# Two attention stages: float32 value products of paired heads in the column halves, done several key chunks at a time

## The chip, the core and the metric

One core of a Trainium2 chip runs the whole kernel as one program. Its engines work side by side, each through its own list of instructions in order, and meet only at semaphores: PE (TensorE, matrix products, writes to PSUM), DVE (VectorE), ACT (ScalarE), POOL (GpSimd) and SP (SyncE, which issues DMAs). The metric is the device time of one execution in microseconds. It is 3150.88 before the change, the median of three runs (3150.29 to 3154.43).

## What is computed

Four layers of a gated transformer; each adds a cross attention and a feed-forward step to x, of shape (2, 1024, 256) in float32, with a context of (2, 154, 256). The change touches two of the four attentions, L1 and L3. Both are a softmax attention of x over the context and itself; cut to what matters:

```python
# L3: 16 heads of 64
q, k, v = split_heads(xn @ Wq), split_heads(xn @ Wk), split_heads(xn @ Wv)   # xn: layernorm of x
mem = split_heads(ctx @ Wm)
k, v = concat([k, mem]), concat([v, mem])            # 1024 + 154 = 1178 keys
attn = softmax(q k^T * 64 ** -0.5)
x = x + tanh(g) * ((attn v) merged @ Wo + bo)
# L1: 4 heads of 64, same shape; q and k are normalised per head, and a mask hides some of the context's keys
```

## The kernel before

The stages run one after the other. The L1 attention (`l1_attention`, its products from about 428 to 720 us of the profile) and the L3 attention (`l3_attention`, 1614 to 2775 us) share the class `Attention` and the functions `attention_pe`, `attention_act`, `attention_dve`, `attention_pool` and `attention_sync`, one per engine.

The work is cut into units. A unit is one pair of heads for one batch element: 4 units in L1 and 16 in L3. `attention_units` writes the first unit and the last three out and puts the others of L3 in a loop of two units per turn. A unit has 40 slots. A slot n is one block of 512 queries, one head and one chunk of keys (ten chunks: eight of 128, then 78 and 76). Before, `n // 20` is the block, `(n // 10) % 2` the head and `n % 10` the chunk.

What a slot does: PE makes the scores with the keys on the partitions (`multiply_keys`, L2000 and L2001: two products of 512 columns into one of two score banks `st_bank`; the second adds the low parts of the split operands and minus the maximum). ACT takes the exponential into `pt` (L2047). PE multiplies the probabilities with the values (`multiply_values`, L1987) into `o_bank`, adding up over the ten chunks. The values have a 65th column of ones, so row 64 of the result is the total of the probabilities.

In L1 the value product is a plain float32 product, which PE carries out as two records in the profile. In L3 (`split=True`) it is three products of a reduced float32 type: ACT takes the exponential twice (L2046 gives the rounded `pt_hi`, L2047 the full value), DVE subtracts (L2157, `pt_lo`), and PE multiplies v with pt_hi, v_lo with pt_hi and v with pt_lo. The values lag four slots behind the keys in L3, and two in L1.

Other work of a unit rides in fixed slots (`side_slots`), in the same order on every engine that takes part, through two banks `side`:

- "q0" to "v4" (L3 alone): the projections of the next unit's queries, keys and values, kept by ACT and DVE as high and low parts;
- score tiles of the next unit with the queries on the partitions (`scores_pe`, L1934, 16 per unit from slot 8 in every second slot): three products into `s_bank`, the one buffer of three banks, of which DVE takes the largest per query (`largest`, L2127). Tile n+1 is made when the maximum of tile n is taken. "nA" and "nB" turn the maxima and put them into `q2`;
- "o0" to "o7": the output projection of the unit before, added to x by DVE (L2119).

After ten slots of a head `keep_group` copies `o_bank` to `out`. SP carries the row of totals out to 128 partitions, DVE inverts it (`invert_group`), SP carries it back through DRAM to 64 partitions, and POOL multiplies (`scale_group`, L2192). This happens four times per unit.

What sets the order: each engine goes through the slots in the order n = 0 to 39. On PE a slot is keys, side work, values. On DVE it is side work, the maximum, then the subtraction of the slot. On ACT it is the exponentials and then the copies of side work.

Of the kernel before, what the change touches and what calls it, by code (L numbers as in the profile page):

```python
# [5 lines left out]

# [1766 lines left out]
class Attention:  # L1773
# [4 lines left out]
    def __init__(self, nc, sb, psum, sem, projected, gate, split=False, out_t=None):  # L1778
        self.gate, self.split = gate, split
        self.lag = 4 if split else 2  # L1780
        self.slots_together = 1 if split else 2
        self.pt_slots = 5 if split else 4
        self.exp_slots = 4
        self.prepares = 8 if split else 7
# [45 lines left out]
    def last(self, unit):  # L1830
        done, read = self.uses_before(unit)
        return Uses(["nB", *FIRST_OUT, *LAST_OUT, *OWN_FIRST], done, read, len(self.first_order), unit * 16 + 16)

    def epilogue(self, unit):
        done, read = self.uses_before(unit)
        return Uses(["tr", "ts", *OWN_LAST], done + 13, read, len(self.first_order) + 13, 0)


class Projection:


# [12 lines left out]
def attention_prepare(pool, chip, a):  # L1854
# [20 lines left out]
def number(unit, g):  # L1875

    return unit * GROUPS + (g + 1)


def side_pe(pe, chip, a, uses, name, unit, u, project):  # L1880
# [5 lines left out]
    if name[0] == "n":  # L1886
        h = "AB".index(name[1])
        pe.wait_ge(a.maxed, uses.maxima + (8 if h == 0 else 0))
        ins = pe.transpose(bank[0:8, 0:P], a.maxima[:, h * 8:h * 8 + 8], chip.ident[:])
    elif name == "tr":  # L1890
        pe.wait_ge(a.o_kept, number(unit, GROUPS - 1) + 1)
        for n in range(BLOCK // P):
            ins = pe.matmul(bank[:, n:n + 1], a.out[HEAD:HEAD + 1, 1, n * P:(n + 1) * P], chip.ones[HEAD:HEAD + 1, 0:1], start=True, stop=True)
    elif name == "ts":
        pe.wait_ge(a.diagonal_made, 1)
        ins = pe.matmul(bank[:], chip.ones[:], a.diagonal[:], start=True, stop=True)
    elif name[0] == "o":
        t = int(name[1])
        if t == 0:
            pe.wait_ge(a.ot_done, number(unit, -3) + 3)  # L1900
            project.w_out_ready(pe, unit, u)
        if t == 4:
            pe.wait_ge(a.ot_done, number(unit, -1) + 3)
        ins = pe.matmul(bank[:, 0:D], a.out_t[:, 1 - u, t * P:(t + 1) * P], project.w_out(unit), start=True, stop=True)
    elif name[0] == "e":
        t = int(name[1])
        if t % 4 == 0:
            pe.wait_ge(a.ot_done, number(unit, 1 if t == 0 else 2) + 3)
            if t == 4:
                pe.wait_ge(a.side_read[uses.bank("ts")], uses.read_with("ts"))  # L1910
            project.w_out_ready(pe, unit + 1, 1 - u)
# [6 lines left out]
def scores_pe(pe, a, unit, u, n, mask, uses, project):  # L1918
# [1350 lines left out]
```

## Time and profile before

| | us |
|---|---|
| median of three runs | 3150.88 |
| span of the profiled execution | 3153.9 |
| PE busy | 2847.3 (90%) |
| DVE busy | 1901.6 (60%) |
| ACT busy | 1430.5 (45%) |
| POOL busy | 581.9 (18%) |

The span runs from the first to the last instruction of one profiled execution. A busy share is a mean over stages with different limits, so what is read below are stretches of the two attentions. Records of PE overlap, as a product's end lies behind the start of the next: the pace of PE is read from start to start.

### The profile page before, as it was taken

Reading aid. Unit: us, or ns where it says so; the run is one execution under the profiler, and the core shown is the slowest. Engines: PE = TensorE matmul, PEld = TensorE weight load, DVE = VectorE, ACT = ScalarE, POOL = GpSimd, SP = SyncE. Lnnn points to the kernel's source line nnn. Section 1 sums busy time; section 2 is a strip of 40 time slices with the busy share of each in tenths; the row PEclk is TensorE's granted clock in tenths of the full one; section 3 lists DMA queues with packets and bytes.
Section 4 is the critical chain, followed back from the end, with each engine's and each line's share of the span. In section 5 each row is a group of like instructions: output and inputs, shape, how many; then the busy total and the mean of one; then the engine's idle time right before and its main releaser. Section 6 shows DMA issues by size and latency. Waiting matters only on the chain. (4 is left out here: it accounts for less than half of the span.)

```text
span 3153.9 us, 46493 instructions
## 1 busy us (share of the span) xinstructions
PE 2847.3 (90%) x14008; PEld 2140.0 (68%) x14009; DVE 1901.6 (60%) x3606; ACT 1430.5 (45%) x2987; POOL 581.9 (18%) x653
## 2 busy tenths in 40 slices
PE   6796869996998889999779999999999999979997
PEld 4696545555887678999647767666666777646665
DVE  4413555526555444344568888888888888764443
ACT  1232544431211114444347777677677777821111
POOL 0132110001443110000100000000000000006776
PEclk8698879995999789999889999999999999979999
DMA  1343011002322011000011111111111011024655
GB/s 41 104 143 120 1 33 22 24 9 94 105 91 97 16 33 36 14 27 0 11 29 32 27 28 30 24 30 24 34 31 32 22 32 24 11 69 133 162 145 122
DMA packets 152524, 162.28 MB, mean 51 GB/s; under 512 B 41234, under 2 KB 121974, under 8 KB 152118
## 3 DMA queue, kind: packets, MB, share of 16 engines
q1 hardware_dynamic: 114678, 102.40, 12.1%
q0 software_dynamic: 21280, 34.11, 4.7%
q10 hardware_dynamic: 16416, 24.12, 2.3%
q8 instruction: 51, 0.84, 0.1%
q14 instruction: 99, 0.81, 0.1%
HBM read 114.16 MB, written 27.51 MB: 45 GB/s over the span
## 5 line engine op out<-in xcount | busy, mean ns | idle before, releaser
L2046 ACT ACTIVATE l3a_pt_hi<-l3a_banks 128x512 fp32r<-128x512 f32 (+2 forms) x640 | 382.3, 597 | 302.1 <-PE l3a_banks L1987 249.2
L2157 DVE TENSOR_TENSOR l3a_pt_lo<-l3a_pt,l3a_pt_hi 128x512 fp32r<-128x512 f32 (+2 forms) x640 | 469.1, 741 | 65.2 <-ACT l3a_pt L2047 60.5
L2047 ACT ACTIVATE l3a_pt<-l3a_banks 128x512 f32<-128x512 f32 (+2 forms) x640 | 378.1, 591 | 0.0
L2127 DVE TENSOR_REDUCE l3a_maxima<-l3a_banks 128x1 f32<-128x1178 f32 x256 | 351.1, 1374 | 3.5 <-PE l3a_banks L1934 3.3
L1987 PE MATMUL l3a_banks<-l3a_pt_hi,l3a_v 128*65 128x512 f32 (+2 forms) x640 | 287.1, 449 | 5.6 <-DVE l3a_pt_lo L2157 3.2
L2192 POOL TENSOR_TENSOR l3a_out_t<-l3a_out,l3a_shared 64x512 f32<-64x512 f32 x64 | 86.6, 1353 | 1092.1 <-DMA l3a_shared<-l3a_inverse 1092.1
L2000 PE MATMUL l3a_banks<-l3a_q,l3a_k 128*128 128x512 f32 (+2 forms) x640 | 253.6, 396 | 9.8 <-ACT l3a_pt L2047 8.3
L2001 PE MATMUL l3a_banks<-l3a_q,l3a_k 72*128 72x512 f32 (+5 forms) x640 | 253.0, 395 | 0.0
L1987 PE MATMUL l3a_banks<-l3a_pt_hi,l3a_v_lo 128*65 128x512 f32 (+2 forms) x640 | 252.2, 394 | 0.0
L1987 PE MATMUL l3a_banks<-l3a_pt_lo,l3a_v 128*65 128x512 f32 (+2 forms) x640 | 252.1, 394 | 0.0
L1934 PE MATMUL l3a_banks<-l3a_k,l3a_q 128*128 128x512 f32 (+1 forms) x768 | 208.3, 380 | 7.4 <-DVE l3a_maxima L2127 7.4
L1934 PEld LDWEIGHTS l3a_banks<-l3a_k,l3a_q 128*128 128x128 f32 x768 | 142.1, 191 | 41.6 <-DVE l3a_maxima L2127 14.1
L2000 PEld LDWEIGHTS l3a_banks<-l3a_q,l3a_k 128*128 128x128 f32 (+2 forms) x640 | 115.5, 180 | 73.4 <-ACT l3a_pt L2047 10.7
L1610 ACT ACTIVATE l2f_hidden_hi<-l2f_p_h,l2f_b_pair 128x512 fp32r<-128x512 f32 x128 | 89.3, 697 | 150.3 <-PE l2f_p_h L1563 140.0
L2941 POOL DMA_INDIRECT out_dram<-l3f_y_rows,l3f_token_index x96 | 147.8, 1539 | 40.9 <-issue 28.2
L1662 DVE TENSOR_TENSOR l2f_hidden_lo<-l2f_hidden,l2f_hidden_hi 128x512 fp32r<-128x512 f32 x128 | 88.6, 692 | 107.6 <-ACT l2f_hidden L1611 107.6
L1987 PE MATMUL l1a_banks<-l1a_pt,l1a_v 128*65 128x512 f32 (+2 forms) x320 | 151.6, 596 | 1.7 <-ACT l1a_out L2061 1.7
L1002 PE MATMUL l1f_p_h<-l1f_xt_tile,l1f_w 128*128 128x128 f32 x1184 | 142.3, 279 | 7.1 <-issue 6.1
L1002 PEld LDWEIGHTS l1f_p_h<-l1f_xt_tile,l1f_w 128*128 128x128 f32 x1184 | 138.0, 195 | 14.5 <-issue 14.1
L3037 PE MATMUL l3f_p_h<-l3f_xt,l3f_w 128*128 128x320 f32 x512 | 144.8, 436 | 1.2 <-DVE l3f_xt L3199 1.2
L1577 PE MATMUL l2f_p_y<-l2f_w_hi,l2f_hidden_lo 128*128 128x256 f32 x512 | 144.7, 283 | 0.0
L1577 PE MATMUL l2f_p_y<-l2f_w_hi,l2f_hidden_hi 128*128 128x256 f32 x512 | 144.6, 282 | 0.0
(597 smaller groups left out, 5891.8 us busy)
## 6 DMA issues: line engine op xcount, KB each, us to landing
l3f_w<-in_L_ffn_w SPq DMA_DIRECT2D x96, 256.0 KB, 3.6
l0f_w<-in_L_ffn_W ACTq DMA_DIRECT2D x12, 1024.0 KB, 6.7
l1f_w<-in_L_ffn_W ACTq DMA_DIRECT2D x18, 512.0 KB, 4.7
l2f_w<-in_L_ffn_w SPq DMA_DIRECT2D x16, 512.0 KB, 4.6
l3a_q<-l3a_q SPq DMA_DIRECT2D x64, 128.0 KB, 2.3
l3a_k<-l3a_k SPq DMA_DIRECT2D x64, 128.0 KB, 2.3
l3a_shared<-l3a_inverse SPq DMA_DIRECT2D x64, 128.0 KB, 3.2
l0f_w<-in_L_ffn_W SPq DMA_DIRECT2D x4, 1024.0 KB, 7.5
```

Of the source, the lines that this page charges most:

```text
L1002: ins = pe.matmul(p_h[:, bank, (f % 2) * P:(f % 2 + 1) * P], w[:, u, c, f * P:(f + 1) * P], xt_tile[:, c * P:(c + 1) * P], start=c == 0, s ...
L1577: ins = pe.matmul(p_y[:, bank, half * D:(half + 1) * D], h[:, n % 2, f, j * P:(j + 1) * P], a[:, u, 1, f * D:(f + 1) * D], start=f == 0 an ...
L1934: ins = pe.matmul(banks[:, c, 0:end - at], lhs, a.k1[:, u, h, at:end], start=True, stop=not masked)
L1987: ins = pe.matmul(a.o_bank[0:HEAD + 1, :], v[0:rows, u, c, h, :], pt[0:rows, slot, :], start=c == 0 and k == 0, stop=c == KEY_CHUNKS - 1 a ...
L2000: pe.matmul(a.st_bank[0:rows, n % 2, :], a.k1[:, u, h, row:row + rows], a.q1[:, u, h, queries], start=True, stop=False)
L2001: pe.matmul(a.st_bank[0:rows, n % 2, :], a.k2[second, u, h, row:row + rows], a.q2[second, u, h, queries], start=False, stop=True).then_inc ...
L2046: act.activation(a.pt_hi[0:rows, n % a.pt_slots, :], a.st_bank[0:rows, n % 2, :], ACT.Exp, bias=bias, scale=scale)
L2047: act.activation(a.pt[0:rows, n % 4, :], a.st_bank[0:rows, n % 2, :], ACT.Exp, bias=bias, scale=scale).then_inc(a.exped, 1)
L2127: dve.tensor_reduce(a.maxima[:, n:n + 1], banks.rearrange("p a b -> p (a b)")[:, 0:KEYS], AX.X, ALU.max).then_inc(a.maxed, 1)
L2157: dve.tensor_tensor(a.pt_lo[0:rows, slot, :], a.pt[0:rows, n % 4, :], a.pt_hi[0:rows, slot, :].bitcast(F32), ALU.subtract).then_inc(a.lo_m ...
L2941: pool.indirect_dma_start(sums, bass.IndirectOffsetOnAxis(token_index[0:n, u, j:j + 1], 0), y_rows[0:n, u, j, :], None, bounds_check=TOKEN ...
L3037: ins = pe.matmul(p_h[:, k + f, 0:CAP], w[:, u, c, f * P:(f + 1) * P], xt[:, c, u * CAP:(u + 1) * CAP], start=c == 0, stop=c == DC - 1)
```

## The change

The same is computed in both attentions, in another order and another form:

- The two heads of a pair now alternate: `slot_of(n)` gives block `n // 20`, head `n % 2`, chunk `n % 20 // 2`. Two slots with the same chunk are a pair.
- The value products are plain float32 in both attentions, with 64 columns of values; head 0 writes partitions 0 to 63 of `o_bank` and head 1 partitions 64 to 127. pt_hi, pt_lo, v_lo and the column of ones go. L3 takes one exponential per slot; two more per block (one for each head, at chunk 0) go straight into `sums`.
- They are done in groups: in L3 five pairs at a time, in L1 three, three and four per block, behind the keys of the pair after the group. `pt` keeps 16 slots in L3 and 10 in L1.
- The totals: DVE adds the two halves of each further pair to `sums` in one operation of 128x1024 (nine per block), and PE adds over the partitions with two products with a matrix of ones (`totals_pe`, "t0" and "t1"). ACT keeps the result, and the way through SP, DVE and POOL is gone once per block for both heads instead of once per head and block.
- The output projection makes two tiles of 256 columns into one bank ("o0" to "o3"), and DVE adds them to x with one operation of 512 columns.
- "nA" and "nB" now belong to a block each instead of a head, with two operations of 8x512 on DVE in place of one of 8x1024. The order of the score tiles changes with it (`maxima_tile`); their slots and their one buffer don't.
- L1's copies of v are left out, and its products read `v_all`. At the end of the last unit the diagonal and its product go.

The diff, cut to its core:

```diff
+def slot_of(n):
+    return n // SLOTS_OF_BLOCK, n % 2, n % SLOTS_OF_BLOCK // 2
+def maxima_tile(m):
+    return m // 4 % 2, m // 8 * 4 + m % 4
...
+def totals_pe(pe, chip, a, bank, b):
+    for h in range(2):
+        ins = pe.matmul(bank[h * HEAD:(h + 1) * HEAD, :], chip.ones[:, 0:HEAD], a.sums[:, b, h, :], start=True, stop=True)
+    return ins
+def out_pe(pe, a, bank, parity, t, w_out):
+    for i in range(2):
+        ins = pe.matmul(bank[:, i * D:(i + 1) * D], a.out_t[:, parity, (t + i) * P:(t + i + 1) * P], w_out, start=True, stop=True)
+    return ins
...
-    def multiply_values(unit, u, n):
-        parts = ((a.v, a.pt_hi), (a.v_lo, a.pt_hi), (a.v, a.pt_lo)) if a.split else ((a.v, a.pt),)
-        for k, (v, pt) in enumerate(parts):
-            ins = pe.matmul(a.o_bank[0:HEAD + 1, :], v[0:rows, u, c, h, :], pt[0:rows, slot, :],
+    def multiply_values(unit, u, pairs):
+        for pair in pairs:
+            pe.wait_ge(a.exped, unit * SLOTS_OF_UNIT + (2 * pair + 2 + 2))
+            for h in range(2):
+                pe.matmul(a.o_bank[h * HEAD:(h + 1) * HEAD, :], project.values(unit, u, c, h), a.pt[0:rows, a.pt_slot(u, 2 * pair + h), :],
+                          start=c == 0, stop=c == KEY_CHUNKS - 1).then_inc(a.pv_done, 1)
...
+    begins = [0] + a.group_ends[:-1]
+    for pair in range(SLOTS_OF_UNIT // 2):
+        for n in (2 * pair, 2 * pair + 1):
             multiply_keys(n)
+        for n in (2 * pair, 2 * pair + 1):
             side_work(n)
+        if pair in begins[1:]:
+            multiply_values(unit, u, range(begins[begins.index(pair) - 1], pair))
+        elif pair == 0 and not is_first(unit):
+            multiply_values(unit - 1, 1 - u, range(begins[-1], SLOTS_OF_UNIT // 2))
...
 (attention_act)
-        if a.split:
-            act.activation(a.pt_hi[0:rows, n % a.pt_slots, :], a.st_bank[0:rows, n % 2, :], ACT.Exp, bias=bias, scale=scale)
+        if c == 0:
+            act.activation(a.sums[0:rows, b, h, :], a.st_bank[0:rows, n % 2, :], ACT.Exp, bias=bias, scale=scale)
...
 (attention_dve, behind the maximum of the slot)
-            dve.tensor_tensor(a.pt_lo[0:rows, slot, :], a.pt[0:rows, n % 4, :], a.pt_hi[0:rows, slot, :].bitcast(F32), ALU.subtract)
+        if h == 1 and c > 0:
+            total = a.sums[0:rows, b, :, :].rearrange("p h q -> p (h q)")
+            dve.tensor_tensor(total, total, a.pt[0:rows, slot:slot + 2, :].rearrange("p h q -> p (h q)"), ALU.add).then_inc(a.summed, 1)
...
-        a = Attention(nc, sb, psum, sem, projected=True, gate=chip.gates[:, 3:4], split=True)
+        a = Attention(nc, sb, psum, sem, projected=True, gate=chip.gates[:, 3:4], pairs_kept=8, groups=(5, 5))
...
+            a = Attention(nc, sb, psum, sem, projected=False, gate=chip.gates[:, 1:2], pairs_kept=5, groups=(3, 3, 4),
```

## Rows read from the trace of the kernel before

**Rows 1.** Busy by stretch: PE, PEld, DVE, ACT, POOL, clock, DMA, GB/s.

```profile
1640.00:2700.00 1060.00, 1047.84 (x4811) 736.54 (x4811) 925.98 (x1328) 759.18 (x1525) 79.95 (x59) 1.00 0.13 28
428.00:720.00 292.00, 278.91 (x961) 156.01 (x961) 126.55 (x152) 120.99 (x225) 20.31 (x16) 0.97 0.09 20
```

**Rows 2.** Who waited for whom, PE, 1640 to 2700: total, times, longest.

```profile
PE l3a_banks L2000 <- ACT l3a_pt L2047: 8.3, 5, 1.9
```

**Rows 3.** Timeline of DVE, "nB" of successive units: start, length.

```profile
2036.30 1.22 DVE L2090 TENSOR_TENSOR l3a_q<-l3a_side,l3a_minus 8x1024 fp32r<-8x1024 f32 x1
2107.48 1.22 DVE L2090 TENSOR_TENSOR l3a_q<-l3a_side,l3a_minus 8x1024 fp32r<-8x1024 f32 x1
...
555.56 1.22 DVE L2090 TENSOR_TENSOR l1a_q<-l1a_side,l1a_minus 8x1024 fp32r<-8x1024 f32 x1
624.96 1.22 DVE L2090 TENSOR_TENSOR l1a_q<-l1a_side,l1a_minus 8x1024 fp32r<-8x1024 f32 x1
```

**Rows 4.** Timeline of PE in one unit of L3.

```profile
1998.44 1.88 PE L2677 MATMUL l3a_side<-chip_xt,l3a_w 128*128 128x512 f32 x4
...
2007.77 1.05 PE L2669 MATMUL l3a_side<-l3a_w,chip_xt 128*128 128x128 f32 x8
...
2036.73 0.70 PE L1934 MATMUL l3a_banks<-l3a_k,l3a_q 128*128 128x512 f32 x3
2037.27 0.40 PE L1987 MATMUL l3a_banks<-l3a_pt_hi,l3a_v 128*65 128x512 f32 x1
2037.50 0.40 PE L1987 MATMUL l3a_banks<-l3a_pt_hi,l3a_v_lo 128*65 128x512 f32 x1
2037.73 0.39 PE L1987 MATMUL l3a_banks<-l3a_pt_lo,l3a_v 128*65 128x512 f32 x1
2037.96 0.39 PE L2000 MATMUL l3a_banks<-l3a_q,l3a_k 128*128 128x512 f32 x1
2038.19 0.39 PE L2001 MATMUL l3a_banks<-l3a_q,l3a_k 72*128 72x512 f32 x1
```

**Rows 5.** Timeline of PE and its weight loads in one unit of L1.

```profile
605.43 0.27 PE L1936 MATMUL l1a_banks<-l1a_mask_row,l1a_mask_ones 128*128 128x154 f32 x1
...
605.54 1.88 PE L1987 MATMUL l1a_banks<-l1a_pt,l1a_v 128*65 128x512 f32 x4
...
605.98 0.14 PEld L1987 LDWEIGHTS l1a_banks<-l1a_pt,l1a_v 128*65 128x65 f32 x1 [0.29 <-issue]
606.40 0.14 PEld L1987 LDWEIGHTS l1a_banks<-l1a_pt,l1a_v 128*65 128x65 f32 x1 [0.29 <-issue]
```

**Rows 6.** Groups by shape, ACT: busy us, mean ns, idle before.

```profile
L2047 ACT ACTIVATE l3a_pt<-l3a_banks 128x512 f32<-128x512 f32 x512 | 303.1, 592 | 0.0
```

**Rows 7.** Groups by shape, DVE.

```profile
L2157 DVE TENSOR_TENSOR l3a_pt_lo<-l3a_pt,l3a_pt_hi 128x512 fp32r<-128x512 f32 x512 | 383.1, 756 | 58.0 <-ACT l3a_pt L2047 54.1
L2127 DVE TENSOR_REDUCE l3a_maxima<-l3a_banks 128x1 f32<-128x1178 f32 x256 | 351.1, 1374 | 3.5 <-PE l3a_banks L1934 3.3
L1408 DVE SCALAR_TENSOR_TENSOR chip_x<-l2a_po,chip_gates,chip_x 128x512 f32<-128x512 f32 x16 | 12.0, 751 | 27.5 <-PE l2a_po L1280 19.6 <-PE l2a_po L1321 7.8
L1124 DVE TENSOR_TENSOR chip_x<-chip_x,l1f_gbf 128x1024 f32<-128x1024 f32 x4 | 4.8, 1266 | 0.0
L1631 DVE TENSOR_TENSOR l2f_x_lo<-chip_xt,l2f_x_hi 128x1024 fp32r<-128x1024 f32 x4 | 4.6, 1212 | 0.0
```

**Rows 8.** L3's first maxima (timeline), and the score tiles' group.

```profile
1601.58 10.41 DVE L2127 TENSOR_REDUCE l3a_maxima<-l3a_banks 128x1 f32<-128x1178 f32 x8
1603.01 0.79 PE L1934 MATMUL l3a_banks<-l3a_k,l3a_q 128*128 128x512 f32 x3 [1.22 <-DVE l3a_maxima L2127]
...
L1934 PE MATMUL l3a_banks<-l3a_k,l3a_q 128*128 128x512 f32 (+1 forms) x768 | 208.3, 380 | 7.4 <-DVE l3a_maxima L2127 7.4
```

**Rows 9.** Timeline of L3: POOL's product and DVE's subtractions beside it.

```profile
2045.06 1.29 POOL L2192 TENSOR_TENSOR l3a_out_t<-l3a_out,l3a_shared 64x512 f32<-64x512 f32 x1 [14.33 <-DMA l3a_shared<-l3a_inverse]
...
2045.38 2.11 DVE L2157 TENSOR_TENSOR l3a_pt_lo<-l3a_pt,l3a_pt_hi 128x512 fp32r<-128x512 f32 x2
```

More of the change, by code:

```diff
@@ L1773, with __init__ @@
 class Attention:
[L1778 to L1784, printed above, removed]
+    def __init__(self, nc, sb, psum, sem, projected, gate, pairs_kept, groups, out_t=None):
+        self.gate = gate
+        self.group_ends = [b * KEY_CHUNKS + end for b in range(BLOCKS_PER_BATCH) for end in itertools.accumulate(groups)]
+        self.totals_slots = {"t1": 2 * groups[0] + 1, "t0": SLOTS_OF_BLOCK + 2 * groups[0] + 1}
+        self.pairs_kept = pairs_kept
+        self.pt_slots = 2 * pairs_kept
+        self.prepares = 8
         self.q1 = sb("q1", [P, 2, 2, SEQ], F32R)
@@ L1862, in attention_prepare @@
     ones(a.k2[0:8, :, 1, :])
-    ones(a.v[:, :, :, :, HEAD:HEAD + 1])
-    if a.split:
-        zeros(a.v_lo[:, :, :, :, HEAD:HEAD + 1])
+    ones(a.sums[:, 1, :, :])
+    zeros(a.out[:, 1, :])
     zeros(a.out_t[:, 1, :])
@@ L1915, in side_pe, with scores_pe @@
     ins.then_inc(a.side_done, 1)
-def scores_pe(pe, a, unit, u, n, mask, uses, project):
-    h, t = n // 8, n % 8
-    banks = a.s_bank if unit is not None else a.first_banks[n % 2]
-    if n == 0:
+def scores_pe(pe, a, unit, u, m, mask, uses, project):
+    h, t = maxima_tile(m)
+    banks = a.s_bank if unit is not None else a.first_banks[m % 2]
+    if m == 0:
         project.keys_ready(pe, 0 if unit is None else unit, uses)
@@ L2004, in side_work @@
     def side_work(n):
-        for name, slot in slots.items():
-            if slot == n and name in uses.names:
-                side_pe(pe, chip, a, uses, name, unit, u if name[0] in "oe" else 1 - u, project)
+        for name in uses.names:
+            if slots[name] == n:
+                side_pe(pe, chip, a, uses, name, unit, u if name[0] in "oet" or name == "nB" else 1 - u, project)
         if is_first(unit) and n < len(OWN_SCORES):
@@ L2027, in attention_pe, with sums_before @@
     if not following:
-        for n in range(SLOTS_OF_UNIT - a.lag, SLOTS_OF_UNIT):
-            multiply_values(unit, u, n)
+        multiply_values(unit, u, range(begins[-1], SLOTS_OF_UNIT // 2))
+def sums_before(a, unit, b, c):
+    j = c - a.pairs_kept
+    return number(unit, b - 1) * SUMS_OF_BLOCK + ((j if j >= 0 else 1 + j) + a.pairs_kept)
 def attention_act(act, a, unit, u, uses, scale, project, mask=None, following=True):
-    slots = side_slots(bool(a.parts), is_first(unit))
+    slots = side_slots(a, is_first(unit), following)
@@ L2048, in attention_act @@
+        act.activation(a.pt[0:rows, a.pt_slot(u, n), :], a.st_bank[0:rows, n % 2, :], ACT.Exp, bias=bias, scale=scale).then_inc(a.exped, 1)
+        for name in uses.names:
+            if slots[name] == n and name[0] == "t":
+                keep_totals(act, a, uses, name)
+            elif slots[name] == n and following:
+                keep_part_act(act, a, uses, name, unit + 1, 1 - u)
         if following:
-            for name, slot in slots.items():
-                if slot == n and name in uses.names:
-                    keep_part_act(act, a, uses, name, unit + 1, 1 - u)
@@ L2145, in attention_dve @@
                     keep_part_dve(dve, a, uses, name, unit + 1, 1 - u)
+        for name in ("t1", "t0"):
+            if slots[name] + INVERT_AFTER == n:
+                invert_totals(dve, a, number(unit, {"t1": -1, "t0": 0}[name]), int(name[1]))
         if is_first(unit) and n < len(OWN_SCORES):
```

348 lines of the change are left out of this document (161 added, 187 removed).

## Prediction

> **What bounds the kernel now.** I read the table by stage first. In the L3 attention's steady part the tensor engine (PE) is busy 1047.84 of 1060 us at a granted clock of 1.00 (the 2.4 GHz level), the vector engine (DVE) 925.98, ACT 759.18; in the L1 attention PE is busy 278.91 of 292 us and DVE only 126.55 [rows 1]. The reader is to see that PE is the bound in both, and that DVE is the next one in L3 (87%) and far behind in L1. The view of who waits for whom agrees: the longest wait of PE in those 1060 us is 8.3 us in total [rows 2]. So a unit (one pair of heads of one batch element, 40 slots) lasts as long as its PE work. One unit takes 2107.48 - 2036.30 = 71.18 us in L3 and 624.96 - 555.56 = 69.40 us in L1, read at the same instruction of two units [rows 3].
>
> **The prices on PE.** In the timeline what counts is the distance from start to start, not the length of a record. In L3 the three value products start at 2037.27, 2037.50 and 2037.73 and the two key products behind them at 2037.96 and 2038.19: 0.23 us each; the score tile before them takes 2037.27 - 2036.73 = 0.54 [rows 4]. So a slot costs 5 x 0.23 = 1.15, of which 0.69 is values. In L1 a float32 value product is two records: four records take 1.88 with one tail, and the weight loads of successive ones stand at 605.98 and 606.40, so a record takes 0.43 and a product 0.86 [rows 5]. A projected part of 512 columns is the same four records in 1.88, so 1.72; one of the values' parts is eight short records in 1.05, so about 0.85 [rows 4].
> The sum of L3 before: 40 x 1.15 = 46.0; 16 score tiles 8.6; parts 4 x 1.72 and about 4.7 for the keys' context part and five parts of values, 11.6; eight output tiles of two 256-column records, 8 x 0.43 = 3.4. That is 69.6 of the 71.18; 1.6 are small things that I keep.
>
> **The price of the new value products.** A pair of slots (two heads, one key chunk) is now two float32 products in the two column halves: four records, A1 A2 B1 B2. No row of before shows two halves working at once, so this is bounded from both sides. If they don't overlap, a pair costs 4 x 0.43 = 1.72, against 2 x 0.69 = 1.38 now in L3 and 1.72 now in L1. If they do, and matmuls start in order, B1 runs beside A2 and B2 beside the next A1: a burst of G pairs takes (2G + 1) records instead of 4G. With groups of five, 11 x 0.43 = 4.73. I take overlap, since in the rows of before different operands do stream back to back with no gap, and the halves share no output rows; the other end is a rival below.
> In the timeline the load of the next record lies inside the running record of the same rows (605.98 inside the record that begins 0.43 behind 605.54) [rows 5]. The Trainium skill, "TensorE: Matmul & The Clock Gate", Part 3, says that a weight load overlaps a running matmul only where the row groups differ; two column halves share their row groups, so by that rule the load would be exposed; this trace shows ordinary loads hidden and no run shows halves. The same section gives 2.38 times for three column tiles; by an estimate from it two halves would gain 2 x 2.38 / 3 = 1.59, a burst would be 8.6 / 1.59 = 5.4 us and the total about 50 us higher than mine.
> Entering and leaving the halves has no row either. One empty pipeline, by the tail of a record, 0.39 - 0.23 = 0.16 [rows 4], at each end: 0.3 per burst; ends 0 and 0.6.
>
> **PE after, part by part, L3.** Keys 40 x 0.46 = 18.4. Values four bursts, 18.9, and 1.2 for entering and leaving. Totals (new): two per unit, each two products with ones in the two halves, 3 x 0.43, 2.6 in all. Scores 8.6, parts 11.6, outputs 3.4, rest 1.6 unchanged (out_pe only puts two tiles in one bank). Sum 66.3, which is 4.9 less than 71.18.
> ACT loses one of its two exponentials of 0.592 per slot [rows 6], over 20 us a unit, and the v copies get fewer: nothing gained, it waits for PE today. It gets two copies of totals and two first exponentials more, under cover. DVE loses 40 subtractions of 0.756 [rows 7] and ten v_lo, and gets 18 adds of 128x1024. For those the nearest rows are the same form at 1.212 and 1.266 [rows 7]; operations that follow each other on DVE overlap by 0.08 (eight maxima in 10.41, 1.30 each for 1.374 [rows 7, 8]), so 1.15 per add, ends 1.13 and 1.27. The normalisation on SP and POOL goes from four chains to two per unit; their wait has several slots of room in both.
>
> **The new wait.** There is one score buffer (three banks): scores_pe waits for maximum m before tile m+1, and DVE's program is, per pair from pair 4 to 19: maximum (1.30), then the add of that pair (1.15): 2.45 us. PE, in the pairs without a burst, has only two key pairs and a score tile: 4 x 0.23 + 0.54 = 1.46. Today PE has 2.84 in a pair, and DVE's answer (1.30 + 2 x 0.62 = 2.5) is in time; with the values gone to bursts it is not. In a burst pair DVE is done after 2.45 us, PE after 6.2, so DVE idles there and can't work ahead, as its next maximum needs the next tile. What stands behind the waiting score tile is all of PE: the next keys, then ACT. The same wait can be seen today where nothing covers it: in L3's first maxima a tile starts only at 1603.01, after 1.22 us idle "<-DVE l3a_maxima" [rows 8].
> Per unit: 13 pairs x (2.45 - 1.46) = 12.9. Off it: v1, v2 and v4 fall into pairs 4 and 6 and fill 2.0; each of four output pairs adds 0.86 on PE and 0.67 on DVE (0.751 less the overlap [rows 7]), fills 0.8 in all. On it: the new nA is two operations of 8x512, about as the one of 1.22 now [rows 3], 1.2 more on DVE's way. Waits 11.3. Unit after: 66.3 + 11.3 = **77.6, +6.4**. The Trainium skill, "TensorEngine Tiling (Array Packing)", PSUM Bottleneck, says that tiling speeds up TensorE but not the emptying of PSUM; here that would be DVE's read of the score banks, and by that rule the sign is the one I forecast.
>
> **L1.** Before: values 34.4, keys 18.4, scores 16 x 0.64 = 10.2 (0.54 and a mask product, 605.54 - 605.43 = 0.1 [rows 5]), outputs 3.4, rest 3.0. After: values by groups 3, 3, 4 per block, 2 x (7 + 7 + 9) = 46 records, 19.8; six bursts x 0.3 = 1.8; totals 2.6; the others stay: 59.2, 10.2 less. Waits: DVE had room here but now has the same 2.45 against 0.92 + 0.64 = 1.56: 12 pairs x 0.89 = 10.7, less 0.6, plus 1.2 for nA; in pairs 1 to 3 ACT's copies make PE wait about 1 more (0 to 2). Unit 71.5, +2.1: PE's gain is eaten.
>
> **The sum.** L3: 14 units at the full period, 14 x 6.4 = 90; unit 0, whose own maxima keep DVE longer in both kernels, +5; the last unit has no scores: keys 18.4, bursts 20.1, totals 2.6, outputs 3.4, and 16 pairs at ACT's round (two exponentials behind 0.46 of keys and 0.17 of tail, 1.35) instead of 0.92, 6.9: 51.4 against 49.4, +2. L1: three units +6; the last one, without scores, loses 14.6 of values and gains waits and totals, -5. The two ends lose the diagonal and one wide product, -3. Together +95. The profiled execution spans 3153.9, the median of the runs is 3150.88, 3.0 less: 3153.9 + 95 - 3 = **3246 us**. Own range: add at 1.27 and POOL's product beside DVE (two subtractions took 2.11 instead of 1.3 [rows 9]; two such a unit) +2.2 a unit, entering and leaving +-1.2 a unit, waits 2 us shorter where side work fills better: 3190 to 3300.
>
> **Rivals.**
> 1. *The halves don't overlap* (the change doesn't do what it says), or only in part. A burst of five is 20 records, 8.6 us: +3.87 x 4 x 16 = 248 in L3, 34 records x 0.43 x 4 = 58 in L1: 3246 + 306 = 3552. For it: no row shows overlap. Against: nothing shown forbids it. In part: 3300 to 3552. Chance 0.15.
> 2. *Faster: PE stays the bound.* Place: the score tile behind the maximum. It decides if maximum and add together come under PE's 1.46 in a plain pair. Then units are 66.3 and 60.2: 14 x -4.9 and 3 x -9.2, the first and last units and the two ends together -10, and 3 for the median: 3045. Against: the two rows for 1.30 and 1.15 and the order of DVE's program. Chance 0.16.
> 3. *Faster: a half-width record is short.* With 0.23 in place of 0.43 a burst is 2.2 shorter: -8.8 a unit in L3, -9.2 in L1: 3246 - 16 x 8.8 - 4 x 9.2 = 3068. Against: 65 columns of 128 cost a full 0.43 today [rows 5]. Chance 0.12.
> 4. *Gains and waits cancel* within the measurement, 3145 to 3157: 0.04.
>
> **How the numbers follow.** The forecast, halves overlap and the maxima hold PE back, has 0.53. A measurement of this kernel can tell about 0.2% from no change. Faster 0.16 + 0.12 = 0.28, same 0.04, slower 0.53 + 0.15 = 0.68. Range: my own 3190 to 3300 and down past rivals 3 and 2, 3040 to 3300; left out is rival 1, 0.15, and a little on each side.
>
> **What would show it.** In the profile after: the half-width records of one head starting beside those of the other, a burst of five pairs in 4.7 to 5.2 us; PE idle before score tiles, "<-DVE maxima", near 11 us a unit, 160 us in L3 in all, where it is 7.4 now [rows 8]; adds of 1.2 us; a unit of 77 to 78 us in L3 and 71 to 72 in L1. Wrong it is if PE stays over 95% busy in L3, if bursts take 8 us, or if records come at half the distance.

## The result, and the profile after

| | before | after |
|---|---|---|
| median of four runs each, us | 3152.65 | 3227.99 (3222.73 to 3230.24) |
| ratio, 95% interval | | 1.0235 [1.0222, 1.0249] |
| span of the profiled execution | 3153.9 | 3221.0 |
| L1 attention, from POOL's first addition of the bias to DVE's last addition of an output to x | 402.9 (317.7 to 720.6) | 392.5 (311.5 to 704.0) |
| L3 attention, the same way | 1198.4 (1575.0 to 2773.4) | 1287.6 (1553.7 to 2841.3) |

The change costs 75 us where 95 were forecast. The cost lies in L3: +89.2 there, -10.4 in L1, and -11.7 in the stages whose code is the same. Busy by stretch, as in [rows 1]; the last three rows lie inside one unit of L3:

```profile
1660.00:2750.00 1090.00, 981.69 (x4103) 564.98 (x4104) 748.37 (x753) 462.97 (x893) 35.50 (x28) 0.94 0.11 26
421.00:715.00 294.00, 249.03 (x1021) 139.25 (x1022) 212.38 (x228) 127.33 (x230) 12.34 (x17) 0.92 0.10 23
2045.40:2056.00 10.60, 8.54 (x25) 5.96 (x27) 9.07 (x9) 2.42 (x5) 0.00 (x0) 0.68 0.00 0
2056.00:2060.40 4.40, 4.40 (x23) 1.27 (x19) 1.61 (x2) 0.58 (x1) 0.00 (x0) 1.00 0.03 1
2060.40:2072.40 12.00, 10.08 (x40) 6.82 (x38) 9.96 (x10) 5.14 (x10) 0.00 (x0) 0.86 0.04 2
```

PE has come down from 99% busy to 90% in L3, and its granted clock from 1.00 to 0.94; ACT and DVE have less to do than before. The units, by "nA" of L3 and then of L1 on DVE's timeline (those of [rows 3] are "nA" too, not "nB"; for a distance from start to start that makes no difference), and a row of pairs in L3 that have no burst:

```profile
2045.37 1.38 DVE L2129 TENSOR_TENSOR l3a_q<-l3a_side,l3a_minus 8x512 fp32r<-8x512 f32 x2
2123.93 1.37 DVE L2129 TENSOR_TENSOR l3a_q<-l3a_side,l3a_minus 8x512 fp32r<-8x512 f32 x2
...
548.68 1.37 DVE L2129 TENSOR_TENSOR l1a_q<-l1a_side,l1a_minus 8x512 fp32r<-8x512 f32 x2
618.15 1.37 DVE L2129 TENSOR_TENSOR l1a_q<-l1a_side,l1a_minus 8x512 fp32r<-8x512 f32 x2
...
2062.19 1.39 DVE L2157 TENSOR_REDUCE l3a_maxima<-l3a_banks 128x1 f32<-128x1178 f32 x1 [4.58 <-PE l3a_banks L1960]
...
2065.28 1.38 DVE L2157 TENSOR_REDUCE l3a_maxima<-l3a_banks 128x1 f32<-128x1178 f32 x1
2066.58 1.22 DVE L2197 TENSOR_TENSOR l3a_sums<-l3a_sums,l3a_pt 128x1024 f32<-128x1024 f32 x1
2067.71 1.38 DVE L2157 TENSOR_REDUCE l3a_maxima<-l3a_banks 128x1 f32<-128x1178 f32 x1
```

A unit of L3 now lasts 78.56 us (71.18 in [rows 3]), one of L1 69.47 here and 70.57 the one before it (69.40 in [rows 3]). Behind a burst DVE has been idle for 4.58 us; then it works without a gap for some pairs, 2.43 us for a maximum and an add (2065.28 to 2067.71), where a maximum alone takes 1.30 to the start of the next operation. PE in the same unit, then the waits of PE from 1660 to 2750:

```profile
2045.40 0.80 PE L1960 MATMUL l3a_banks<-l3a_k,l3a_q 128*128 128x512 f32 x3 [0.58 <-DVE l3a_maxima L2157]
2046.04 0.43 PE L2022 MATMUL l3a_banks<-l3a_q,l3a_k 128*128 128x512 f32 x1
...
2049.23 1.35 PE L1960 MATMUL l3a_banks<-l3a_k,l3a_q 128*128 128x512 f32 x3 [2.06 <-DVE l3a_maxima L2157]
2050.37 1.99 PE L1906 MATMUL l3a_side<-l3a_wo,l3a_out_t 128*128 128x256 f32 x4
...
2053.02 0.63 PE L2022 MATMUL l3a_banks<-l3a_q,l3a_k 128*128 128x512 f32 x1
2053.45 0.63 PE L2023 MATMUL l3a_banks<-l3a_q,l3a_k 128*128 128x512 f32 x1
...
2056.00 4.46 PE L2010 MATMUL l3a_banks<-l3a_pt,l3a_v 128*64 128x512 f32 x20
2060.39 0.51 PE L2022 MATMUL l3a_banks<-l3a_q,l3a_k 128*128 128x512 f32 x1
...
2069.14 1.35 PE L1960 MATMUL l3a_banks<-l3a_k,l3a_q 128*128 128x512 f32 x3 [0.68 <-DVE l3a_maxima L2157]
...
2072.40 4.52 PE L2010 MATMUL l3a_banks<-l3a_pt,l3a_v 128*64 128x512 f32 x20
2076.84 0.49 PE L2022 MATMUL l3a_banks<-l3a_q,l3a_k 128*128 128x512 f32 x1
```

```profile
PE l3a_banks L1960 <- DVE l3a_maxima L2157: 93.1, 97, 2.1
PE l3a_side L2698 <- DVE l3a_k L2141: 13.0, 14, 0.9
```

The burst of 20 records takes 2060.39 - 2056.00 = 4.39 us, 0.22 each: the halves do work side by side. That burst stands behind the totals, which are in the halves too; the next one, behind a product over the whole width, takes 2076.84 - 2072.40 = 4.44. The score tile waits for the maximum, as forecast. Two things were not forecast. One is the wait of a projection for DVE (the second line of the waits), 0.9 us once a unit. The other is the clock: behind the wait of 2.06 us a tile takes 2050.37 - 2049.23 = 1.14 from start to start and a key product 0.43, where they took 0.64 and 0.23. That is the lower level of the clock, 1.2 GHz (0.68 granted in the stretch), and it is back at 1.00 in the burst. It falls a second time in the unit, behind waits of 1.24 and 0.68 (2069.14, 0.86 in the stretch), until the next burst.

### The profile page after: what moved, and what is told of

Read it like the earlier page. It is cut to its first block and busy times, and to the rows that moved or that the text cites. A ratio compares the mean times of both kernels' runs of the same rounds, so it can differ in the third digit from the quotient of the medians.

```text
span 3221.0 us, 44360 instructions
## 1 busy us (share of the span) xinstructions
PE 2778.5 (86%) x13516; PEld 1957.4 (61%) x13517; DVE 1838.4 (57%) x3076; ACT 1127.5 (35%) x2323; POOL 527.2 (16%) x614
## 5 line engine op out<-in xcount | busy, mean ns | idle before, releaser
L2197 DVE TENSOR_TENSOR l3a_sums<-l3a_sums,l3a_pt 128x1024 f32<-128x1024 f32 (+2 forms) x288 | 348.6, 1211 | 19.3 <-ACT l3a_pt L2076 17.9
L1960 PE MATMUL l3a_banks<-l3a_k,l3a_q 128*128 128x512 f32 (+1 forms) x768 | 223.0, 404 | 109.6 <-DVE l3a_maxima L2157 109.5
L2022 PE MATMUL l3a_banks<-l3a_q,l3a_k 128*128 128x512 f32 (+2 forms) x640 | 306.4, 479 | 4.5 <-ACT l3a_pt L2076 2.7
L2010 PE MATMUL l3a_banks<-l3a_pt,l3a_v 128*64 128x512 f32 (+2 forms) x1280 | 287.3, 595 | 0.0
L2023 PE MATMUL l3a_banks<-l3a_q,l3a_k 72*128 72x512 f32 (+5 forms) x640 | 266.7, 417 | 0.0
L2230 POOL TENSOR_TENSOR l3a_out_t<-l3a_out,l3a_shared 128x512 f32<-128x512 f32 x32 | 40.6, 1269 | 1219.3 <-DMA l3a_shared<-l3a_inverse 1219.3
L2010 PEld LDWEIGHTS l3a_banks<-l3a_pt,l3a_v 128*64 128x64 f32 (+2 forms) x1280 | 88.5, 137 | 173.4 <-issue 155.4
L1578 PE MATMUL l2f_p_y<-l2f_w_lo,l2f_hidden_hi 128*128 128x256 f32 x512 | 143.5, 280 | 0.0
L1611 ACT ACTIVATE l2f_hidden_hi<-l2f_p_h,l2f_b_pair 128x512 fp32r<-128x512 f32 x128 | 89.2, 697 | 150.7 <-PE l2f_p_h L1564 140.9
L2023 PEld LDWEIGHTS l3a_banks<-l3a_q,l3a_k 72*128 72x128 f32 (+5 forms) x640 | 124.7, 195 | 22.9 <-issue 6.7
L2706 PE MATMUL l3a_side<-chip_xt,l3a_w 128*128 128x512 f32 x256 | 120.1, 611 | 3.6 <-ACT chip_xt L141 2.0
```

The costliest lines, as they stand in the source:

```text
L1578: ins = pe.matmul(p_y[:, bank, half * D:(half + 1) * D], h[:, n % 2, f, j * P:(j + 1) * P], a[:, u, 1, f * D:(f + 1) * D], start=f == 0 an ...
L1960: ins = pe.matmul(banks[:, c, 0:end - at], lhs, a.k1[:, u, h, at:end], start=True, stop=not masked)
L2010: pe.matmul(a.o_bank[h * HEAD:(h + 1) * HEAD, :], project.values(unit, u, c, h), a.pt[0:rows, a.pt_slot(u, 2 * pair + h), :], start=c == 0 ...
L2022: pe.matmul(a.st_bank[0:rows, n % 2, :], a.k1[:, u, h, row:row + rows], a.q1[:, u, h, queries], start=True, stop=False)
L2023: pe.matmul(a.st_bank[0:rows, n % 2, :], a.k2[second, u, h, row:row + rows], a.q2[second, u, h, queries], start=False, stop=True).then_inc ...
L2197: dve.tensor_tensor(total, total, a.pt[0:rows, slot:slot + 2, :].rearrange("p h q -> p (h q)"), ALU.add).then_inc(a.summed, 1)
```

## The experiments

"Unit" is a unit of L3 in the inner turns of the loop, start to start on DVE. Each run was compared with runs of the kernel before on the same chip.

| run | median, us | ratio to before [95%] | unit |
|---|---|---|---|
| e1_small_add | 3132.27 | 0.9929 [0.9908, 0.9950] | 72.0 |
| e4_deferred | 3182.91 | 1.0086 [1.0066, 1.0105] | 75.2 |
| e5_fill | 3250.34 | 1.0307 [1.0285, 1.0329] | 79.4 |
| e11_half_fill | 3206.59 | 1.0162 [1.0142, 1.0182] | 77.0 |
| e6_head_major | 3382.58 (one run) | | 87.1 to 88.7 |
| e7_single | 3177.02 | 1.0073 [1.0056, 1.0090] | 74.4 and 75.8 |
| e9_single_early | 3123.38 | 0.9906 [0.9878, 0.9933] | 69.9 and 73.4 |
| e12_twos | 3112.82 | 0.9867 [0.9847, 0.9886] | 69.9 and 71.0 |
| e8_only_l1 | 3148.81 | 0.9986 [0.9972, 1.0000] | 71.1 and 75.0 to 77.4 |
| e10_both_single | 3105.05 | 0.9843 [0.9820, 0.9867] | 69.9 and 73.1 |
| e13_twos_ones | 3084.19 | 0.9780 [0.9751, 0.9809] | 69.9 and 71.0 |
| e14_both_twos | 3099.20 | 0.9840 [0.9809, 0.9871] | 69.9 and 70.8 to 73.0 |

### Is it the add, or the one score buffer? e1_small_add

```diff
-            total = a.sums[0:rows, b, :, :].rearrange("p h q -> p (h q)")
+            width = 4 if a.parts else BLOCK
+            total = a.sums[0:rows, b, :, 0:width]
...
```

> In L3 alone the add of a pair touches 8 of its 1024 columns (the summing of the other totals is left out); its place, its waits and its semaphores stay. Theory A, the prediction's own: what holds PE in a plain pair is DVE's work, 1.30 for the maximum and 1.13 for the add. Without the add the maximum alone is under PE's 1.46, PE is the bound again, and the L3 unit falls from 78.56 to 64 to 66 us, the whole to about 3040. Rival B, the one score buffer: tile and maximum can only take turns, 0.71 us for the tile to its end and 1.38 for the maximum make a round of about 2.1 whatever the add costs. Then a plain pair falls only from 2.43 to 2.1, the unit by 13 x 0.33 = 4.3 to about 74, the whole to about 3165. Rival C, the granted clock alone is what costs: the waits stay, the unit stays over 77.

Measured: unit 72.0. (What follows L3 gets other data here, so the units are what counts.) DVE in a pair without a burst, and PE's score tiles:

```profile
2108.39 1.38 DVE L2157 TENSOR_REDUCE l3a_maxima<-l3a_banks 128x1 f32<-128x1178 f32 x1 [0.82 <-PE l3a_banks L1960]
...
2107.55 0.80 PE L1960 MATMUL l3a_banks<-l3a_k,l3a_q 128*128 128x512 f32 x3 [0.56 <-DVE l3a_maxima L2157]
2109.83 0.81 PE L1960 MATMUL l3a_banks<-l3a_k,l3a_q 128*128 128x512 f32 x3 [0.56 <-DVE l3a_maxima L2157]
```

With the add as good as gone, tile still follows tile after 2109.83 - 2107.55 = 2.28 us: 0.8 for the tile and 1.4 for its maximum, one behind the other as there is one buffer, and both engines wait in turn. So theory A falls and rival B stands; rival C, the clock alone, falls too, as the unit is not over 77. The unit is 72.0, not B's 74: the add had cost more than 13 x 0.15. That behind it the output's addition (0.66 more in four pairs), "nA" and the slow clock lengthened DVE's way too is argued, not measured one by one. Even without the add next to nothing is won over before: 72.1 a unit on the mean of 14, where the kernel before has 72.3, and 1192.8 for the L3 stage against 1198.4.

### The adds moved to where DVE is idle: e4_deferred

```diff
-        if h == 1 and c > 0:
+        for pair in ADDS[bool(a.parts)].get(n // 2, ()) if n % 2 == 1 else ():
...
+ADDS = {True: {1: (1,), 2: (2,), 3: (3,), 5: (4, 5), 10: (6, 7, 8, 9), 15: (11, 12, 13, 14), 19: (15, 16, 17, 18, 19)},
...
```

> The same 18 adds of a unit in both attentions, but moved out of the plain pairs to the pairs with a burst, behind the maximum: in L3 two at pair 5, four at 10, four at 15, five at 19, one each at 1 to 3; in L1 three at 6, 10, 13, 16 and 19. Theory A: DVE has 1.30 in a plain pair against PE's 1.46, PE is the bound, the L3 unit is 65 to 67 us and the whole about 3040. Rival B, the one score buffer: a plain pair still lasts the round of tile and maximum, about 2.1, so the L3 unit is about 74 and the whole about 3165; in the burst pairs 1.30 and four adds of 1.13 are 5.8, about what PE needs there. If the adds in the burst pairs delay the next maximum, somewhat more than that.

Measured: 75.2 a unit. Pairs without a burst have 2.28 here too (maxima at 2060.89, 2063.18 and 2065.46), so B again. The rest went elsewhere: five adds in a row took 7.46 us with "nB" behind them, and the projection that needs its bank waited for that.

```profile
2066.76 7.46 DVE L2201 TENSOR_TENSOR l3a_sums<-l3a_sums,l3a_pt 128x1024 f32<-128x1024 f32 x5
2074.26 1.38 DVE L2129 TENSOR_TENSOR l3a_q<-l3a_side,l3a_minus 8x512 fp32r<-8x512 f32 x2
```

```profile
PE l3a_side L2710 <- DVE l3a_q L2129: 16.4, 14, 1.2
```

### What does the clock cost? e5_fill and e11_half_fill

```diff
+        plain = a.parts and following and n >= 8 and n // 2 not in begins
+        for _ in range(2 if plain else 0):
+            pe.matmul(a.st_bank[0:rows, n % 2, :], a.k1[:, u, h, row:row + rows], a.q1[:, u, h, queries], start=True, stop=True)
```

In e11_half_fill the range is 1 in place of 2.

> In L3, in the 13 pairs from pair 4 on that have no burst, the first key product of each slot is done three times, each time anew into the same bank: 4 more records of 0.23 us, 0.92 a pair, 12 us a unit, the same scores. PE's pair becomes 1.46 + 0.92 = 2.38, just under DVE's 2.43. If PE waits in these pairs anyway and the granted clock falls because it waits, the extra work goes into the waits, the clock goes back to 1.00, and the unit stays at 78 to 80 or falls to 75 to 77. If the wait costs and the clock does not follow it, the unit stays at 78 to 81 with the clock at 0.94. If the unit is PE's own work and no wait, it grows by the 12 to about 90.

> As e5_fill with half the filling: the first key product of a slot is done twice in the 13 pairs without a burst, 2 more records of 0.23 us a pair, 6 us a unit, the same scores. PE's pair is 1.46 + 0.46 = 1.92, well under the 2.28 to 2.43 of maximum and add, so PE itself can't be the bound of these pairs; only the clock changes. If the fall of the granted clock to 0.94 costs the changed kernel time, the clock comes back towards 1.00 and the unit falls from 78.4 to 75 to 77.5. If its loss lies wholly in the waits, the unit stays at 78 to 79.

Measured: 79.4 with 12 us more of PE work in a unit, and 77.0 with 6 us more, 21 us less in all than the changed kernel. Busy by stretch and PE's waits, e5_fill, then e11_half_fill:

```profile
1660.00:2750.00 1090.00, 1054.24 (x4747) 655.17 (x4748) 738.56 (x744) 472.74 (x882) 34.33 (x27) 1.00 0.11 26
...
PE l3a_side L2701 <- DVE l3a_k L2144: 13.0, 14, 0.9
PE l3a_banks L1960 <- DVE l3a_maxima L2160: 12.8, 14, 0.9
PE l3a_side L1919 <- DVE l3a_maxima L2160: 8.6, 14, 0.7
```

```profile
1660.00:2750.00 1090.00, 1026.98 (x4532) 605.70 (x4532) 755.72 (x764) 482.19 (x901) 35.47 (x28) 1.00 0.11 26
...
PE l3a_banks L1960 <- DVE l3a_maxima L2160: 38.5, 57, 1.6
```

In both the clock is back at 1.00. In e11_half_fill PE can't be the bound of the filled pairs (1.92 against 2.28 to 2.43), so the 1.4 us by which its unit is shorter than 78.4 is an estimate of what the lower clock costs: a slow tile lengthens the round, as the maximum can't start before it ends. e5_fill gives an estimate of PE's own work: 79.4 less 12.0 of filling less 2.5 of waits (34.4 us in 13.7 units) is 64.9. So at the full clock 77.0 - 64.9 = 12.1 us of a unit are beyond PE's own work. In e11_half_fill 6.0 of them are filled and the view shows 4.3 as waits; 1.8 it doesn't show as either.

### Do the halves overlap in any order? e6_head_major

```diff
-            for h in range(2):
+            for h in range(0 if a.parts else 2):
...
+        for h in range(2 if a.parts else 0):
+            for pair in pairs:
...
                 pe.matmul(a.o_bank[h * HEAD:(h + 1) * HEAD, :], project.values(unit, u, c, h), a.pt[0:rows, a.pt_slot(u, 2 * pair + h), :],
...
```

> In L3 a burst does the five products of head 0 first and then the five of head 1, the same 20 records. If records overlap only with a following record of the other column half, a burst is 20 x 0.43 = 8.6 us in place of 4.39, and the unit grows by 4 x 4.2 = 17 to about 95 (less what the waits behind it give back). If a record of 64 columns is simply shorter (0.22), the burst stays at 4.4 and the unit at 78.6.

Measured: a burst of 2101.54 - 2094.47 = 7.07 us. PE and then its weight loads:

```profile
2094.47 7.14 PE L2018 MATMUL l3a_banks<-l3a_pt,l3a_v 128*64 128x512 f32 x20
2101.54 0.50 PE L2030 MATMUL l3a_banks<-l3a_q,l3a_k 128*128 128x512 f32 x1
...
2095.38 0.14 PEld L2018 LDWEIGHTS l3a_banks<-l3a_pt,l3a_v 128*64 128x64 f32 x1 [0.29 <-issue]
2095.81 0.14 PEld L2018 LDWEIGHTS l3a_banks<-l3a_pt,l3a_v 128*64 128x64 f32 x1 [0.29 <-issue]
```

A record of 64 columns is not short: within one head the loads come one by one every 0.43 us. Only around the change of head do they come in twos and threes, 2097.10 to 2097.96. In the changed kernel's own burst they come in twos all along:

```profile
2096.62 0.14 PEld L2010 LDWEIGHTS l3a_banks<-l3a_pt,l3a_v 128*64 128x64 f32 x2 [0.28 <-issue]
2097.05 0.14 PEld L2010 LDWEIGHTS l3a_banks<-l3a_pt,l3a_v 128*64 128x64 f32 x2 [0.28 <-issue]
```

So the overlap comes from alternating the heads. The unit grew by 9.5, less than 17, as the burst grew by 2.7 and not by 4.2.

### Without the groups: e7_single, e9_single_early, e12_twos

```diff
-        a = Attention(nc, sb, psum, sem, projected=True, gate=chip.gates[:, 3:4], pairs_kept=8, groups=(5, 5))
+        a = Attention(nc, sb, psum, sem, projected=True, gate=chip.gates[:, 3:4], pairs_kept=8, groups=(1,) * 10, totals_after=5)
-KEEP_AFTER = 4
+KEEP_AFTER = {True: 2, False: 4}
```

The edit of `KEEP_AFTER` is in e9_single_early and e12_twos alone, and e12_twos has `groups=(2,) * 5`.

> In L3 the value products are no longer grouped: each pair's four records follow the keys and side work of the next pair; the totals stay in their slots. PE then has 0.92 + 0.54 + 4 x 0.215 = 2.3 in every pair, against 2.28 for the round of tile and maximum and 2.43 for DVE's maximum and add. Theory (the grouping leaves pairs that are shorter than that round, nothing else): waits on the maxima almost gone, clock 1.00, unit 66 to 68, the whole about 3228 - 14 x 11.5 - 5 = 3062. Rival (going into the halves and out of them costs 0.3 us each time, 20 times a unit in place of four): unit 71 to 73, the whole 3125 to 3150. Rival (four records don't overlap, only a long row of them does): unit 66 + 20 x 0.43 = 75 or more.

Measured: 3177, 115 over the theory. Timeline of PE, then its waits from 1660 to 2750:

```profile
2017.09 1.08 PE L2011 MATMUL l3a_banks<-l3a_pt,l3a_v 128*64 128x512 f32 x4
2018.10 0.50 PE L2023 MATMUL l3a_banks<-l3a_q,l3a_k 128*128 128x512 f32 x1
2018.44 0.40 PE L2024 MATMUL l3a_banks<-l3a_q,l3a_k 72*128 72x512 f32 x1
...
2019.14 0.70 PE L1961 MATMUL l3a_banks<-l3a_k,l3a_q 128*128 128x512 f32 x3
2019.77 1.08 PE L2011 MATMUL l3a_banks<-l3a_pt,l3a_v 128*64 128x512 f32 x4
```

```profile
PE l3a_banks L2011 <- ACT l3a_out L2093: 40.0, 30, 2.0
PE l3a_banks L1961 <- DVE l3a_maxima L2158: 5.6, 15, 0.4
```

The waits for the maxima are gone (5.6 in place of 93.1), as the theory has it. Two costs had been left out of the theory. The first is that of going into the halves and out of them, 20 times a unit, which the rival had at 0.3: four records take 1.01 and not 0.86, the first key product behind them 2018.44 - 2018.10 = 0.34 and not 0.23, and a tile in front of them 2019.77 - 2019.14 = 0.63 and not 0.54, so 0.26 to 0.35 in all. The second is that the first product of a block now comes so early that it waits for ACT's copy of `o_bank`, twice a unit.

> As in the run with single pairs in L3 (e7_single), and o_bank is copied out two slots earlier (slot 2 of the next block in place of 4). In that run the unit was 75.1 us: PE waited 35.0 us in 13 units for the copy of o_bank, twice a unit, and after the longer of the two (1.89) the pair behind it ran at the clock's lower level. Theory: PE's own work is 65.0 - 4 x 4.39 + 20 x 1.01 = 67.6, the waits for the copy (2.7 a unit) and the slow pair behind them go (2 to 3), the unit falls to 69 to 70.5, the whole to 3177 - 15 x 5.2 = 3100 (3080 to 3115), below the kernel before. Rival (the copy now holds up the exponentials and through them the keys): the waits turn into waits of the key products for ACT, unit 73 or more, the whole over 3145.

Measured: 3123.38, the waits for the copy gone and the unit 69.9; every second unit, at a turn of the loop, lasts 73.4, which leaves the whole 23 over the expected time, but under the kernel before.

> As e9_single_early, with value products in groups of two pairs. Every second pair is then short again: 0.94 for the keys and 0.62 for the tile, 1.56 of PE, against 2.43 for maximum and add. Eight of the 16 pairs with a score tile are short and lose 0.87 each, 7.0; ten entries of 0.15 less save 1.5. Theory (what costs is each pair shorter than the round): unit 69.9 + 5.5 = 75.4, the whole about 3123 + 15 x 5.5 = 3205. Rival (the rate of PE over a whole block counts, and a short pair is made up for by the next): unit 69.9 - 1.5 = 68.4, the whole about 3100.

Measured: 3112.82, unit 69.9, neither the theory's 75.4 nor the rival's 68.4. PE's tiles around a short pair:

```profile
2072.10 1.94 PE L2011 MATMUL l3a_banks<-l3a_pt,l3a_v 78*64 78x512 f32 x8
2073.97 0.50 PE L2023 MATMUL l3a_banks<-l3a_q,l3a_k 128*128 128x512 f32 x1
...
2075.01 0.71 PE L1961 MATMUL l3a_banks<-l3a_k,l3a_q 128*128 128x512 f32 x3
2077.20 0.80 PE L1961 MATMUL l3a_banks<-l3a_k,l3a_q 128*128 128x512 f32 x3 [0.47 <-DVE l3a_maxima L2158]
```

A short pair that stands alone lasts the bare round, 2077.20 - 2075.01 = 2.19, and PE idles 0.47: DVE's add falls beside the next tile, and the long pair behind gives time back. From 1660 to 2700 PE waits 27.4 us for the maxima, against 5.6 in e9_single_early, and yet the inner unit is the same: the ten entries saved presumably pay for that. It is a row of short pairs that pays DVE's 2.43 each time. What twos win over single pairs lies in the units at the turns of the loop, 71.0 in place of 73.4: the 14 units take 988.1 against 999.2.

### L1 alone, and the best of both: e8, e10, e13, e14

e8_only_l1 has L1 as changed and L3 as before; e10_both_single is e9_single_early with `groups=(1,) * 10` and the early copy in L1 too; e13_twos_ones is that with `groups=(2,) * 5` in L3; e14_both_twos has twos in both.

> The change in L1 alone, L3 as before. By the two profiles L3's attention is about 88 us longer after the change, so L1 and its neighbourhood are 10 to 20 shorter: 3130 to 3142. If L1 gains nothing by itself, as the prediction has it (+1), 3148 to 3156.

Measured: -4.6, less than expected. The time lies in the range that was named for no gain in L1, but not for that reason: in its profile the L1 stage is 388.7 long, 14.2 under before, but L3, whose code is that of before, is 1210.0 against 1198.4. All of it lies in the units at the turns of the loop, here one of them by the keys' last part on DVE, in e8_only_l1 and then before:

```profile
1913.80 0.65 DVE L3676 TENSOR_TENSOR l3a_k<-l3a_side,l3a_k 64x154 fp32r<-64x154 f32 x2
1989.72 0.65 DVE L3676 TENSOR_TENSOR l3a_k<-l3a_side,l3a_k 64x154 fp32r<-64x154 f32 x2
```

```profile
1785.21 0.65 DVE L2111 TENSOR_TENSOR l3a_k<-l3a_side,l3a_k 64x154 fp32r<-64x154 f32 x2
1857.73 0.65 DVE L2111 TENSOR_TENSOR l3a_k<-l3a_side,l3a_k 64x154 fp32r<-64x154 f32 x2
```

Every second unit is 71.1 in both; the six at the turns are 75.9 on the mean here (75.0 to 77.4) and 73.9 there (72.5 to 75.0). Over 14 units that makes 1024.2 - 14 x 71.1 = 28.8 us against 1012.5 - 14 x 71.1 = 17.1.

> The same in L1 too: single pairs and the copy two slots earlier. In L1 a pair then has 0.92 + 0.64 + 1.01 = 2.57 of PE, over DVE's 2.43, so no waits: a unit of 20 x (0.92 + 1.01) + 10.2 + 3.4 + 1.8 + 3.0 = 57 in place of 70. Four units: 30 to 45 us less than e9_single_early. Rival (the copies of the next unit's parts on ACT hold up the first pairs): 10 to 30 less.

> The best of both measured: groups of two pairs in L3 (e12_twos, 10.6 us under single pairs) and single pairs in L1 (e10_both_single, 18.3 us under the groups of 3, 3 and 4). The two stages follow each other and share nothing, so the gains should add up: 3123.4 - 10.6 - 18.3 = 3094 (3088 to 3101). If what the loop turns cost changes with the code again, up to 12 us more.

> As the run before it, with groups of two pairs in L1 as well. A short pair in L1 has 0.92 + 0.64 = 1.56 of PE; a short pair that stands alone between long ones waits for the round of tile and maximum, 2.05 to 2.28, as DVE does its add beside the long pair: 0.5 to 0.7 for each of 8, 4 to 5.6, less ten entries of 0.15. Each of three units 2.5 to 4 longer than with single pairs: 3101 to 3107. If a short pair is made up for, 1.5 a unit shorter: 3090.

Measured: e10 is 18.3 under e9 (30 to 45 expected). A unit of L1 is 62.6 there and not 57: a pair lasts 2.79 from tile to tile with PE not waiting (584.60 to 587.39), not 2.57, as the sum had no price for going in and out beside the 1.01. e13 is at 3084.19, the lowest of all, 70 us under before and 4 under the expected range. e14 is at 3099.20, 2 under its range and 15 over e13, as a unit of L1 is 65 to 67 with twos and 62 to 63 with single pairs. So the arithmetic of the change is worth having in both stages; the long groups were what cost. The earlier copy of `o_bank` goes with the short groups: in the changed kernel the value products of L3 never wait (idle time before L2010: 0.0), so there it would have had nothing to give.

## Why the prediction came out as it did

**The wait: right in kind, place and nearly in size.** The forecast's DVE of 2.45 in a pair is 2.43; adds are 1.21 long and 1.13 apart (forecast 1.15). The forecast had 11.3 us of waits a unit; at the full clock the time beyond PE's work is 12.1 by the estimate above, 0.9 of it the projection's wait. PE's own idle time before the tiles is less than the 160 us forecast for all of L3, 109.5 (93.1 in the 14 units shown): a part of the wait passes in products at the lower clock instead.

**The burst: overlap right, size wrong.** 4.39 to 4.44 in place of 4.73 + 0.3. The term that was too high is the record lost at the head of each burst, 0.43: none is lost. Going in and out costs about the 0.3 that it was given, 0.1 to 0.15 in the burst and the rest in its neighbours (e7_single). Four times 0.43 is 1.7; with 64.9 against the forecast 66.3, PE's work was 1.4 too high. By the section of the Trainium skill that the prediction weighed ("TensorE: Matmul & The Clock Gate", Part 3), weight loads of two halves would be exposed; the estimate from it was 5.4 a burst. The measured gain is 8.6 / 4.39 = 1.96 times, not 1.59, so the measurement decides against it for this form.

**The clock: missing.** No step asked what PE's clock does when it waits. [rows 1] have 1.00 in L3, and the change makes it 0.94: 1.4 us a unit. The three together: 77.6 - 1.4 + 0.8 + 1.4 = 78.4, which is what the trace has; that it closes is no test, as 12.1 and 1.4 are differences from it. That the forecast unit came within 0.8 is in part luck: the burst's error and the clock cancel.

**The unit of before: read too short.** 71.18 in [rows 3] is one within a turn of the loop. The 14 units from the first to the last part of the keys take 1012.5 before, 72.3 each, as six of them hold 1.4 to 3.9 more; after, they take 1097.8, 78.4 each and 78.5 from the fourth on: the turns no longer show, presumably as PE waits there anyway. So the units give +85.4 and not 14 x 6.4 = 90, with an error of +0.8 and one of -1.1 that nearly cancel. The first unit and what precedes it add 2.3, the last one and the end 1.6.

**L1: sign wrong.** Forecast +6 for three units and -5 for the last. Measured from the profiles: two units, from "nB" to "nB", 138.75 before and 140.69 after, +1.0 each and not +2.1 (from "nA" to "nA" it is +0.6); the last unit with the end -8.8; the first -2.1, what precedes it -1.4: -10.4. Both terms were taken too high. The clock fell here too, from 0.97 to 0.92. That the bursts are shorter explains part of it, most of all in the last unit, where no score tile waits; this is argued, not tried. The run with L1 alone has -4.6, with L3's turns against it.

**The rivals.** Halves that don't overlap are refuted by the burst, a short half-width record by e6_head_major. The rival with PE as the bound named a false point from which it decides: "if maximum and add together come under PE's 1.46". Without the add next to nothing was won over before: tile and maximum alone have a round of 2.28, and a pair must bring PE at least that much work. In single pairs it does (keys 1.04, tile 0.63, values 1.01), and the waits for the maxima are nearly gone. A second score buffer, the direct test of that round, was not tried. The Trainium skill's remark that tiling does not speed up the emptying of PSUM ("TensorEngine Tiling (Array Packing)", PSUM Bottleneck) had the sign right; e1_small_add shows its size here, 72.0 - 64.9 = 7.1 us a unit.

**The sum.** Forecast +95. In the two profiles +67.1 = 89.2 - 10.4 - 11.7; the last term is the stages with the same code (-6.2 ahead of L1, -4.7 between, -0.8 behind). That it differs at all is seen in e8_only_l1 too (-5.1 ahead of L1); why was not tried. The medians differ by 75.3, as the execution profiled after the change is the fastest of its four (3222.73).

## What to carry to other kernels

Where two engines hand one buffer to and fro, the handing has a round of its own (here 0.8 for the tile and 1.4 for its reading), and each turn must bring the faster engine that much other work; work that is gathered into bursts leaves the turns between them empty, and the burst doesn't give it back. So before grouping work for a cheaper form, add up each turn, not the mean: the same cheaper products, two pairs at a time in L3 and one in L1, with the copy behind them moved earlier, made the kernel 2.2% faster where groups of five, and of three and four, made it 2.35% slower.

## What the runs showed of the hardware that was not expected

- Float32 products of two column halves in alternation run fully side by side: 20 records in 4.39 us (0.22 each) against 0.43 each alone. Going in and out costs 0.15 inside a group, whether of four records (1.01), eight (1.87, 2072.10 to 2073.97 in e12_twos) or twenty (4.44), and 0.11 more on the key product behind it and 0.09 on a tile in front. Head after head they overlap only around the change (7.07).
- More work made the kernel faster: 6 us of repeated products a unit held PE's granted clock at 1.00 in place of 0.94 and took 21 us off the whole. After a wait of 2.06 us a key product took 0.43 in place of 0.23, from 2049.23 up to the burst at 2056.00.
- A turn of the loop costs 1.4 to 3.9 us in the kernel before and up to 6.3 with the same code of L3 in another program (e8_only_l1); PE then waits for the first exponential of the turn, 8.3 of the 13.2 us that five turns cost before and 13.7 of 24.9 in e8_only_l1. The cause stays open.
